# First-layer product ahead of the second-layer product in each step of a fused GNN and expert layer

## The edit

In each step F1mm stands ahead of F2mm on TensorE, high2 ahead of high3 on ScalarE, and low2 takes the place of low3 on VectorE, with low3 where low2 was, behind the statistics. No instruction is added or taken away.

```diff
@@ ScalarE, step
                     high1(s)
+                if s.back(S_T2).exists():
+                    high2(s.back(S_T2))
                 if s.back(S_T3).exists():
                     high3(s.back(S_T3))
-                if s.back(S_T2).exists():
-                    high2(s.back(S_T2))
@@ TensorE, step
                     Wmm(s.back(S_W))
-                if early and s.c == S_F2:
-                    pe.wait_ge(s_w2L, 2)
-                    pe.wait_ge(s_ready, 1)
-                    pe.wait_ge(s_dread, 6)
-                if s.back(S_F2).exists():
-                    F2mm(s.back(S_F2))
...
                 if s.back(S_F1).exists():
                     F1mm(s.back(S_F1))
+                if early and s.c == S_F2:
+                    pe.wait_ge(s_w2L, 2)
+                    pe.wait_ge(s_ready, 1)
+                    pe.wait_ge(s_dread, 6)
+                if s.back(S_F2).exists():
+                    F2mm(s.back(S_F2))
@@ VectorE, step
                     edge_mean_var(prepared)
-                if s.back(S_T3).exists():
-                    low3(s.back(S_T3))
+                if s.back(S_T2).exists():
+                    low2(s.back(S_T2))
                 if g.exists():
                     gate_index(g)
...
                     mean_var(1, s.back(S_STATS))
-                if s.back(S_T2).exists():
-                    low2(s.back(S_T2))
+                if s.back(S_T3).exists():
+                    low3(s.back(S_T3))
```

## The program it belongs to

```python
x = x + relu(gcn(layernorm(x), edges, W, b))          # 12,500 edges, self loops among them
z1 = layernorm(x)
logits = z1 @ Wg + bg
weights, selected = top_k(logits, 2); weights = softmax(weights)
comb = (weights[..., None] * one_hot(selected, 8)).sum(1)
h  = relu(einsum('sd,edf->sef', z1, W1) + b1)         # 8 experts x 32
hs = relu(z1 @ Ws1 + bs1)
y  = einsum('sef,efd->sed', h, W2) + b2
x  = x + einsum('se,sed->sd', comb, y) + 0.5 * (hs @ Ws2 + bs2)
```

## Where the time went without the edit

| | before |
|---|---|
| median of 3 runs | 671.62 us (670.26 to 674.37) |
| the profiled execution's own time | 672.71 us |
| its span | 670.7 us |
| PE (TensorE) busy | 630.4 us, 94% |
| DVE (VectorE) busy | 520.2 us, 78% |
| POOL (GpSimd) busy | 424.4 us, 63% |
| ACT (ScalarE) busy | 355.2 us, 53% |
| the chain that ended last, by engine | PE 54%, POOL 21%, issue 9%, DVE 8%, ACT 4%, DMA 2% |

### Its profile

The page is one execution under the profiler, slowest core; times in us unless marked ns, Lnnn a source line. Parts: engine busy times, 40 slices in busy tenths (PEclk is TensorE's granted clock), DMA queues, the critical chain, the costliest instruction groups (busy, mean ns, idle before and its releaser), DMA issues.

```text
span 670.7 us, 14721 instructions
## 1 busy us (share of the span) xinstructions
PE 630.4 (94%) x3649; PEld 547.9 (82%) x3649; DVE 520.2 (78%) x1640; ACT 355.2 (53%) x738; POOL 424.4 (63%) x1149
## 2 busy tenths in 40 slices
PE   3885599999999999999999999999999999999995
PEld 2764588888888888888888888888888888888884
DVE  8885778878887878788777877888778877887764
ACT  5654455556556556655455445545555555555531
POOL 1476477888888888877755556555655555555551
PEclk9997889999999999999999999999999999999999
DMA  6530545444444444455333342333333333331011
GB/s 165 158 112 16 171 127 174 145 141 141 141 141 159 169 159 157 157 167 159 130 95 102 119 110 94 97 122 110 94 94 112 123 94 94 112 115 57 32 48 50
DMA packets 45866, 79.87 MB, mean 119 GB/s; under 512 B 11190, under 2 KB 11319, under 8 KB 45842
## 3 DMA queue, kind: packets, MB, share of 16 engines
q1 hardware_dynamic: 44082, 73.85, 35.0%
q0 software_dynamic: 1760, 5.77, 2.8%
HBM read 48.29 MB, written 31.31 MB: 119 GB/s over the span
## 4 chain that ended last, share of the span: by engine, by line
PE 54%; POOL 21%; issue 9%; DVE 8%; ACT 4%; DMA 2%; POOLq 1%; SPq 0%; ACTq 0%; DVEq 0%
PE bank L1031 43%; POOL rstd L555 4%; DVE st L1259 3%; POOL staged L627 3%; PE bank L1025 3%; PE bank L1069 3%; POOL both L623 2%; POOL g_roots L544 2%; PE bank L1016 1%; ACT split L803 1%; PE bank L1086 1%; POOL gw L610 1%; DMA cst<-constants_dram 1%; POOL scale L561 1%; ACT staged L781 1%
## 5 line engine op out<-in xcount | busy, mean ns | idle before, releaser
L1031 PE MATMUL bank<-wH,split 128*128 128x512 f32 x624 | 208.9, 395 | 1.3 <-issue 1.3
L1031 PE MATMUL bank<-w1H,split 128*128 128x296 f32 x632 | 145.2, 304 | 8.7 <-DVE split L1410 8.7
L831 ACT ACTIVATE w_nat<-both,shift,scale 128x512 f32<-128x512 f32 x79 | 64.4, 815 | 144.7 <-POOL shift L565 144.7
L1031 PEld LDWEIGHTS bank<-wH,split 128*128 128x128 f32 x624 | 117.7, 189 | 26.7 <-ACT split L803 2.1
L1031 PE MATMUL bank<-wL,split 128*128 128x512 f32 x312 | 123.1, 395 | 0.0
L1031 PEld LDWEIGHTS bank<-w1H,split 128*128 128x128 f32 x632 | 109.2, 193 | 13.5 <-issue 9.2
L824 ACT ACTIVATE both<-bank,dis 128x512 f32<-128x512 f32 x79 | 54.3, 687 | 104.5 <-PE bank L1031 104.5
L623 POOL TENSOR_TENSOR both<-both,xr 128x512 f32<-128x512 f32 x79 | 101.6, 1286 | 1.7 <-ACT both L824 0.3
L615 POOL TENSOR_TENSOR pick<-same,gw 128x16 f32<-128x16 f32 x79 | 17.1, 216 | 116.8 <-DVE same L1439 115.6
L1031 PE MATMUL bank<-w1L,split 128*128 128x296 f32 x316 | 89.8, 304 | 0.0
L1425 DVE COPY lg<-bank 128x8 f32<-128x8 f32 x79 | 13.1, 166 | 88.6 <-PE bank L1031 88.6
(11 more groups left out here) (206 smaller groups left out, 1352.6 us busy)
## 6 DMA issues: line engine op xcount, KB each, us to landing
xr<-in_x_dram SPq DMA_DIRECT2D x78, 256.0 KB, 2.8
out_dram<-both SPq DMA_DIRECT2D x78, 256.0 KB, 2.0
win<-edge_rows SPq DMA_DIRECT2D x73, 258.0 KB, 2.8
edge_rows<-staged SPq DMA_DIRECT2D x18, 516.0 KB, 2.7
w_nat<-in_L_gnn_W_dram SPq DMA_DIRECT2D x1, 1024.0 KB, 7.8
edge_rows<-first_rows SPq DMA_DIRECT2D x2, 512.0 KB, 6.3
w_nat<-in_L_ffn_W_dram SPq DMA_DIRECT2D x4, 128.0 KB
w_nat<-in_L_ffn_W_dram SPq DMA_DIRECT2D x1, 512.0 KB, 5.7
```

Of the source, the lines that this page charges most:

```text
L831: nc.scalar.activation(z1[:, q, :], x1[:, t.c % RING, :], ACT.Identity, bias=shift[:, 1, q:q + 1], scale=scale[:, 1, q:q + 1]).then_inc(s_ ...
L1031: last = mm(out, l, r, start=(i == 0), stop=(i == len(groups) - 1))
```

## On the chip

Change in run time: +0.44%.

| | before | after |
|---|---|---|
| median | 672.24 us (669.14 to 674.37, 20 runs) | 674.85 us (671.96 to 678.63, 20 runs) |
| ratio to before | | 1.0044, 95% interval 1.0027 to 1.0061 |
| the profiled execution's own time | 672.71 us | 672.09 us |
| its span | 670.7 us | 670.0 us |

The account below looks back on a forecast made before the run. TensorE was taken to bound the steps without staging, a chain of waits through VectorE, GpSimd and ScalarE those with staging. 671.6 + 4.5 (staging) - 1 (end) = 675 us, range 669 to 681 us.

Parts of the forecast that it names:

- within 1%: Whole kernel: time within 1% of before, chance 0.73, against 0.08 for faster and 0.19 for slower by over 1%.
- The mechanism: Steps with staging: low2, 0.65 us, stands ahead of the statistics in the chain of waits, where low3 had 0.31 us.
- that term: Steps with staging: about 0.3 us more per pair, some 15 pairs in 230 us, +4.5 us in sum.
- Without staging it can only stay or get longer: Steps without staging: TensorE is busy for all 310 us and no matmul goes, so no gain is possible there.
- The slack of 0.5 us in those steps: Steps without staging: z1 is ready 0.5 us before its transpose loads, covering statistics later by at most 0.3 us.
- 683 us: Steps without staging: statistics 0.7 us later, beyond the slack, would cost 0.2 us in each of some 41 steps.
- The gain of 1 us at the end: Last steps: the last tile's first-layer product no longer stands behind a second-layer product of 1.61 us; -1 us taken.

## Looking back

### Why the prediction was right

The forecast was 675 us within 669 to 681 us, "within 1%" as the likeliest case; 674.85 us was measured, against 672.24 us before. The mechanism was right; that the total came out so close was in part luck, since the errors of its terms cancel.

- **The cause was named rightly, and it is the main cause of the loss:** in the steps with staging (6 to 35, which also fetch and stage edge rows), low2 on VectorE (the low half of z1, 512 columns) takes the place of the shorter low3 (that of the hidden rows, 256 columns) ahead of the statistics, in a loop of waits through VectorE, GpSimd and ScalarE that sets the pace there. From the start of z1's transpose for the 6th tile to that for the 35th the trace has 227.53 us against 224.83 us, +2.70 us. With the new order in the staged steps alone the kernel took 1.0031 of before, with the new order only in the early steps 0.9999 (nothing was forecast there) and only after staging 1.0000. With the new orders of TensorE and ScalarE kept but only half of low2 ahead of the statistics, the stretch fell to 224.50 us and the kernel to 670.21 us. The granted clock does not explain the loss: its mean over the executions was 0.9866 with the change and 0.9868 before.
- **The size of that term was too large.** Forecast were about 0.3 us for each of some 15 pairs of steps, +4.5 us; measured are 0.19 us for each of 14, +2.70 us. Low2 does cost 0.26 us more in the chain (0.57 against 0.31 us), but GpSimd's power for the two scales (rstd), later in the same loop, became shorter by 0.09 us (0.71 against 0.80 us), which the forecast did not have; that leaves 0.17 of the 0.19 us.
- **"Without staging it can only stay or get longer" was wrong by a little.** The forecast took TensorE's work there as fixed, since no matmul goes. The 41 steps between the transposes for the 35th and the 76th tile took 306.21 us instead of 307.09 us: 7.469 us a step instead of 7.490 us, in every kernel with the new order there and in none with the old. TensorE has no gaps in either; the same matmuls follow each other a little closer. Why was not tried.
- **The slack of 0.5 us in those steps held.** The forecast let it cover the later statistics, and named 683 us as the time if it did not. With the change z1 is still ready 0.4 us before its transpose begins to load, and the stretch did not grow. With low3 done twice in the kernel before, the same cover shows: +4.76 us with staging, no change without (307.08 us).
- **The gain of 1 us at the end did not come.** The forecast let the last first-layer product gain what it no longer stands behind. From the transpose for the 76th tile to the end the profiles have 34.94 us against 34.41 us, +0.53 us. In the last two steps that hold both products, the first-layer product now stands first and TensorE waits 1.45 us each time for the copy of z1's high half; before, the second-layer product stood there, after waits of 1.05 and 0.67 us for low3, and the first-layer product followed it without a wait. Where TensorE's granted clock falls in that stretch (to a mean of 0.86 and 0.80 of full in two stretches of 5 us, so partly at the lower of its levels, 1.2 GHz of 2.4), the end takes 36.5 us; how often that happens was not settled.

So the sum was nearer to the measurement than its terms were. Forecast were +4.5 us with staging, 0 without and -1 at the end; the traces have +2.70, -0.88 and +0.53.

### What to carry to other kernels

In a software pipeline, look for the loop of waits from step to step before judging an order by one engine's busy share: VectorE was busy for 78% of the span, and yet 0.31 us more of it, put ahead of the statistics by doing low3 twice, cost 0.34 us in every second step with staging and nothing in the steps where TensorE sets the pace. When a swap brings a longer instruction into such a loop, put only the part ahead that its reader needs first: with the first 256 of low2's 512 columns ahead of the statistics and the rest behind them the kernel took 670.21 us, with the whole ahead 674.85 us. The Trainium skill says much the same in "Perfetto Trace Analysis", section "Optimizing Scalar/DVE Operations": "If Scalar/Vector aren't saturated, but are causing bubbles on other engines, breaking up instructions may allow work to be completed sooner"; this case's runs agree, by the same two numbers.

### What the runs showed of the hardware

GpSimd's power of 128x2 values (rstd) is longer when it starts while VectorE makes the one-hot window (a tensor with scalars, SBUF to SBUF). From the timelines of before and of after:

```profile
303.02 0.34 DVE L1392 TENSOR_SCALAR hot<-cst,win 128x128 fp32r<-128x128 f32 x1
...
303.24 0.79 POOL L555 TENSOR_TENSOR rstd<-ve,half 128x2 f32<-128x2 f32 x1
```

```profile
302.28 0.34 DVE L1392 TENSOR_SCALAR hot<-cst,win 128x128 fp32r<-128x128 f32 x1
...
302.77 0.70 POOL L555 TENSOR_TENSOR rstd<-ve,half 128x2 f32<-128x2 f32 x1
```

Before, the one-hot runs 0.12 us into the power (303.02 + 0.34 - 303.24), which takes 0.79 us. After, it has ended 0.15 us earlier, since low3 and not low2 stands ahead of it, and the power takes 0.70 us. This holds from 95 to 640 us of the two traces: the 55 powers of before that start within a one-hot take 0.78 to 0.79 us, and in after none starts within one and none takes over 0.71 us.

The size does not follow the overlap. With only half of low2 ahead of the statistics the overlap is 0.18 to 0.19 us in all 55, and yet 36 of the powers take 0.73 to 0.74 us and 19 take 0.85 to 0.86 us, as these two:

```profile
285.79 0.34 DVE L1398 TENSOR_SCALAR hot<-cst,win 128x128 fp32r<-128x128 f32 x1
...
285.94 0.74 POOL L555 TENSOR_TENSOR rstd<-ve,half 128x2 f32<-128x2 f32 x1
```

```profile
301.25 0.34 DVE L1398 TENSOR_SCALAR hot<-cst,win 128x128 fp32r<-128x128 f32 x1
...
301.40 0.85 POOL L555 TENSOR_TENSOR rstd<-ve,half 128x2 f32<-128x2 f32 x1
```

The Trainium skill, "SBUF — State Buffer", section "SBUF: two separate sides", says that GpSimd and VectorE share one pair of SBUF ports as a lock, which a VectorE instruction takes when it is in a two-port mode, or when it has two SBUF inputs and the GpSimd instruction reads SBUF, and that whichever starts first holds it for its whole instruction while the other is blocked. The 0.79 us of before agree with a block of about the overlap; the two lengths at one overlap are not explained by it, and no run shows whether the one-hot takes the lock. No run took the overlap away by itself either, so this cause is argued and not shown.

TensorE's granted clock at the end of the kernel is not settled by the order of the work there alone: with two waits of 1.45 us for the same copy and the same order from step 36 on, it stayed at 1.00 in the profile of the change and fell to 0.86 and 0.80 in that of the kernel with the new order after staging only.
